# Experts' products on four 64 by 64 tiles, and half of tile 1's up product ahead of the mix of tile 2

### What is the reference?

```python
h = gelu(cond_128 @ W0 + b0); h = gelu(h @ W1 + b1)
att = softmax(h @ W2 + b2)                               # (32, 8)
agg_w = einsum('bk,koi->boi', att, weight[..., 0])       # (32, 64, 64)
agg_b = att @ bias_k
y = einsum('boi,bih->boh', agg_w, x) + agg_b[:, :, None] # x: (32, 64, 1024), float32
t = y.reshape(2048, 1024)[:, perm].reshape(2048, 16, 64)
t = gelu(einsum('bhd,hdm->bhm', t, up))                  # up: (16, 64, 256)
t = einsum('bhm,hmd->bhd', t, down).reshape(2048, 1024)[:, argsort(perm)]
out = x + t
```

### Which lines change?

`aggregate_rest` made each of its eight products over all 128 rows of the contraction, for a half of the output rows, with 192 columns. Now each is split in two over the 64 rows of each half of the contraction, which belong to outputs 0 to 7 and 8 to 15 of each group of 16, so a product has 96 columns and uses a 64 by 64 tile. The two halves land in two banks. ScalarE takes both banks in one copy instead of one copy for each. The small bias product gets `att_t` twice, so that it fills 64 columns of weights instead of 32. And tile 1's `up(r, 0)` is called before `mix(2)`.

```diff
--- before.py
+++ after.py
@@ -66,7 +66,7 @@
         inv_total = sb("inv_total", [B, 1])
         scale = sb("scale", [B, B])
         att_sel = sb("att_sel", [P, B, 16])
-        att_t = sb("att_t", [P, B])
+        att_t = sb("att_t", [P, 2 * B])
         mix_b_row = sb("mix_b_row", [B, CH])
         bias_terms = sb("bias_terms", [P, BQ, CH])
         ones = sb("ones", [P, P])
@@ -120,7 +120,8 @@
             return slice(i * DH, (i + 1) * DH)
 
         LOADS = [(0, 1), (1, 2), (2, 4), (4, CHUNKS)]
-        REST = (QT - 1) * PAIRS * 16
+        REST = (QT - 1) * PAIRS
+        OH = 16 // 2
 
         def natural_of(r):
 
@@ -140,9 +141,9 @@
 
             return ps[rows, HB + 1, 0:HALF].rearrange("p (n a o) -> p n a o", n=OB, o=16)
 
-        def aggregated_rest(rows, bank):
-
-            return ps[rows, YB + bank, 0:2 * REST].rearrange("p (n a o) -> p n a o", n=2, o=16)
+        def aggregated_rest(rows, h):
+
+            return ps[rows, YB + h, 0:REST * OB * OH].rearrange("p (a n o) -> p a n o", n=OB, o=OH)
 
         block = ctx.enter_context(nc.Block(no_gpsimd_drain=True))
 
@@ -301,12 +302,11 @@
             act.wait_ge(s_trans, 2)
             nc.scalar.activation(xp[:, 1, :, :], ps[:, HB + 2:HB + 4, 0:HALF], ACT.Copy).then_inc(s_xp, 1)
 
-            for bank in range(2):
-                act.wait_ge(s_aggw, 2 + bank)
-                nc.scalar.activation(
-                    mix_w[:, PAIRS:QT * PAIRS, bank * 32:(bank + 1) * 32].rearrange("p a (n o) -> p n a o", n=2),
-                    aggregated_rest(slice(0, P), bank), ACT.Copy).then_inc(s_mixw, 1)
-            nc.scalar.activation(mix_b_row[:, :], ps[0:B, YB, 2 * REST:2 * REST + CH], ACT.Copy).then_inc(s_bias_row, 1)
+            act.wait_ge(s_aggw, 2)
+            nc.scalar.activation(
+                mix_w[:, PAIRS:QT * PAIRS, :].rearrange("p a c -> p (a c)").rearrange("p (x h o) -> p h x o", h=2, o=OH),
+                ps[:, YB:YB + 2, 0:REST * OB * OH].rearrange("p h (x o) -> p h x o", o=OH), ACT.Copy).then_inc(s_mixw, 1)
+            nc.scalar.activation(mix_b_row[:, :], ps[0:B, YB, REST * OB * OH:REST * OB * OH + CH], ACT.Copy).then_inc(s_bias_row, 1)
 
             for r in range(TILES):
                 for c in range(MC):
@@ -409,7 +409,8 @@
             select(0, BQ)
             expert_biases()
             select(BQ, B)
-            nc.vector.tensor_copy(att_t[:, :], ps[:, HB, 192:192 + B]).then_inc(s_att_t, 1)
+            nc.vector.tensor_copy(att_t[:, :].rearrange("p (a b) -> p a b", a=2),
+                                  ps[:, HB, 192:192 + B].rearrange("p (a b) -> p a b", a=1).broadcast_to((P, 2, B))).then_inc(s_att_t, 1)
             take_t(0)
             for r in range(TILES):
                 final(r - 2, 0)
@@ -463,16 +464,16 @@
                 pe.wait_ge(s_sel, 2)
                 pe.wait_ge(s_att_t, 1)
                 pe.wait_ge(s_mixb[0], 1)
-                nc.tensor.matmul(ps[0:B, YB, 2 * REST:2 * REST + CH], att_t[half(0), :], cond[half(0), C_BK:C_BK + CH],
+                nc.tensor.matmul(ps[half(0), YB, REST * OB * OH:REST * OB * OH + CH], att_t[half(0), :], cond[half(0), C_BK:C_BK + CH],
                                  start=True, stop=True)
                 for n in range(OB):
-                    for odd in range(2):
-                        last = nc.tensor.matmul(
-                            aggregated_rest(half(odd), n // 2)[:, n % 2, :, :], cond[:, C_WK + n * CH:C_WK + (n + 1) * CH],
-                            att_sel[:, BQ:B, :].rearrange("p (a h) o -> p a h o", h=2)[:, :, odd, :],
-                            start=True, stop=True)
-                    if n % 2:
-                        last.then_inc(s_aggw, 1)
+                    for h in range(2):
+                        for odd in range(2):
+                            last = nc.tensor.matmul(
+                                aggregated_rest(half(odd), h)[:, :, n, :], cond[half(h), C_WK + n * CH:C_WK + (n + 1) * CH],
+                                att_sel[half(h), BQ + odd:B:2, h * OH:(h + 1) * OH],
+                                start=True, stop=True)
+                last.then_inc(s_aggw, 1)
 
             def bias_first():
 
@@ -495,7 +496,7 @@
                 if m % 2 == 0:
                     pe.wait_ge(s_x_nat[q][m // 2], 16)
                 if n == 0:
-                    pe.wait_ge(s_mixw, 3)
+                    pe.wait_ge(s_mixw, 2)
                 else:
                     pe.wait_ge(s_t_nat, n)
                 if r < TURNED - 1:
@@ -635,8 +636,12 @@
             trans(2)
             up(0, 1)
             for r in range(1, TILES - 1):
-                mix(r + 1)
-                up(r, 0)
+                if r == 1:
+                    up(r, 0)
+                    mix(r + 1)
+                else:
+                    mix(r + 1)
+                    up(r, 0)
                 up(r, 1)
                 trans(r + 2)
                 down(r - 1)
```

### What did one profiled run look like?

One profiled execution on the slowest core, in us unless ns is written; L12 is line 12 of the kernel. 1 busy time (PEld: TensorE's weight loads), 2 busy tenths in 40 slices (PEclk: granted clock), 3 DMA queues, 4 the chain that ended last, 5 costly groups with the idle time before them and its releaser, 6 DMA issues.

```text
span 151.8 us, 6169 instructions
## 1 busy us (share of the span) xinstructions
PE 145.4 (96%) x2799; PEld 68.9 (45%) x2799; DVE 79.4 (52%) x130; ACT 70.4 (46%) x79; POOL 62.6 (41%) x69
## 2 busy tenths in 40 slices
PE   6799999999999999999999999999999999999990
PEld 3374455455445444555456455564543333332240
DVE  2153365655566566556685576755643334444330
ACT  3775743335555433455423553245545555555530
POOL 2712715455543434553335523122345555552242
PEclk9999999999999999999999999999999999999999
DMA  4672989425637686558998777623044455444113
GB/s 112 167 186 77 280 273 321 158 94 168 230 104 229 233 259 201 184 201 252 253 250 242 257 209 182 245 73 133 13 143 140 138 172 176 140 138 140 71 69 138
DMA packets 12153, 26.75 MB, mean 176 GB/s; under 512 B 1632, under 2 KB 6112, under 8 KB 12128
## 3 DMA queue, kind: packets, MB, share of 16 engines
q0 software_dynamic: 5632, 18.88, 40.2%
q1 hardware_dynamic: 6352, 7.48, 15.5%
q10 hardware_dynamic: 144, 0.00, 0.1%
HBM read 15.86 MB, written 10.49 MB: 174 GB/s over the span
## 4 chain that ended last, share of the span: by engine, by line
PE 95%; ACT 1%; DVE 1%; POOL 1%; issue 0%
PE ps L588 36%; PE ps L611 34%; PE ps L559 8%; PE ps L537 6%; PE ps L509 2%; PE ps L620 2%; PE ps L431 2%; PE ps L470 1%; ACT L290 1%; PE ps L532 1%; POOL out L263 1%; PE ps L455 0%; PE ps L483 0%; ACT expd L290 0%; DVE busy L321 0%
## 5 line engine op out<-in xcount | busy, mean ns | idle before, releaser
L316 ACT ACTIVATE hid<-ps 128x1024 f32<-128x1024 f32 x64 | 62.1, 1021 | 70.4 <-PE ps L588 70.4
L588 PE MATMUL ps<-t,up_w 64*64 64x512 f32 x512 | 61.0, 590 | 0.0
L263 POOL DMA_INDIRECT out<-g,idx x32 | 31.1, 971 | 68.7 <-DVE g L401 66.4
L611 PE MATMUL ps<-hid,dn 64*64 64x512 f32 x480 | 58.9, 594 | 0.0
L401 DVE TENSOR_TENSOR g<-ps,g 128x512 f32<-128x512 f32 x60 | 41.3, 688 | 30.3 <-PE ps L611 29.9
L588 PEld LDWEIGHTS ps<-t,up_w 64*64 64x64 f32 x512 | 17.3, 134 | 22.3 <-issue 21.5
L359 DVE COPY xp<-ps 128x512 f32<-128x512 f32 x22 | 15.2, 691 | 21.4 <-PE ps L537 20.8
L611 PEld LDWEIGHTS ps<-hid,dn 64*64 64x64 f32 x480 | 14.8, 134 | 18.5 <-issue 9.6
L559 PEld LDWEIGHTS ps<-mix_w,xp 64*64 64x64 f32 x768 | 15.5, 134 | 12.9 <-issue 9.2
L537 PEld LDWEIGHTS ps<-cond,g 64*64 64x64 f32 x672 | 13.8, 134 | 11.6 <-issue 11.6
L373 DVE TENSOR_TENSOR t<-ps,mix_b 128x512 f32<-128x512 f32 x24 | 16.4, 681 | 3.9 <-PE ps L559 3.9
(11 more groups left out here) (49 smaller groups left out, 28.0 us busy)
## 6 DMA issues: line engine op xcount, KB each, us to landing
x_nat<-xn SPq DMA_DIRECT2D x4, 512.0 KB, 4.9
t_dram<-t_nat SPq DMA_DIRECT2D x8, 256.0 KB, 3.6
mix_b<-bias_dram SPq DMA_DIRECT2D x3, 256.0 KB, 5.0
up_w<-up_l SPq DMA_DIRECT2D x1, 512.0 KB, 5.7
dn<-down_l SPq DMA_DIRECT2D x1, 512.0 KB, 7.6
out<-g,idx POOLq DMA_INDIRECT x32
up_w<-up_l SPq DMA_DIRECT2D x2, 128.0 KB, 2.4
dn<-down_l SPq DMA_DIRECT2D x2, 128.0 KB, 3.6
```

The lines of the kernel that those rows point to most:

```text
L263: pool.indirect_dma_start(out=out, out_offset=bass.IndirectOffsetOnAxis(ap=idx[:, c, q:q + 1], axis=0), in_=g[:, c, q, :], in_offset=None) ...
L316: nc.scalar.activation(hid[:, r % 2, c, :, :], ps[:, HB + 2 * c:HB + 2 * c + 2, :], ACT.Gelu).then_inc(s_gelu, 1)
L588: last = nc.tensor.matmul(ps[half(j), HB + 2 * n + e, :], up_w[half(e), c, n * P + j * DH:n * P + (j + 1) * DH], t[half(e), r % T_RING, :] ...
L611: last = nc.tensor.matmul(ps[half(e), YB + i, :], dn[half(i), c, e, n, :], hid[half(i), r % 2, n, e, :], start=(n == 0), stop=(n == MC - 1))
```

### How fast was the old version?

| | before |
|---|---|
| time, median of 3 runs | 154.87 us (153.83 to 156.6) |
| profiled execution: its own time | 153.66 us |
| profiled execution: its span | 151.8 us |
| TensorE busy | 145.4 us, 96% of the span |
| VectorE, ScalarE, GpSimd busy | 79.4, 70.4, 62.6 us |
| TensorE's share of the chain of waits | 95% |
| granted TensorE clock | 1.00 |

### Faster or slower?

The edit saved 0.65% of the run time.

The kernel with the change takes 152.88 us (median of 22 runs, 152.82 to 154.23); the kernel before takes 153.69 us (median of 22 runs). Between the medians lie 0.81 us, 0.5%. The ratio, taken over all fast runs, those near 154 and 155 us among them, and not over the medians, is 0.9935, 95% interval 0.9912 to 0.9958: 0.65% faster, the interval being 0.4 to 0.9%. The 154.87 us known before was the median of three runs, 156.6, 153.83 and 154.87.

A forecast was written before the change was run, and what follows sets the result against it. The prediction took TensorE to bound the kernel and summed 0.76 us (products), 0.05 (wide bias product) and 0.14 (filled xp wait) to 0.95 us off 154.87, forecasting 153.9 us, range 152.8 to 155.3.

The forecast's parts named there:

- the base: The 154.87 us known before the change, from which the gain was taken; earlier runs spread from 153.83 to 156.6 us.
- TensorE bounds this kernel, so what the start saves moves every later tile: Whole kernel: TensorE busy 96% of the span, 95% of the chain; savings at the start should move later tiles equally.
- a shift in the order of transfers: Behind tile 3's stalled transposes: the order of transfers shifts too, part of the case leaving 155.3 us.
- The experts' and bias products give 0.76 + 0.05 us: Last three quarters' experts' products and bias product before them: new products remove 0.76 us, widened bias product may give 0.05.
- The wait for xp costs 0.14 us and is filled by the swap: Tile 2's mix waits for the copy of xp; half of tile 1's up product in between should fill 0.14 us.
- The single larger copy on ScalarE has over half a microsecond to spare before the first gelu: ScalarE before the first gelu: one copy replaces two of 0.49 us, with over half a microsecond to spare.
- the rival: Tile 3's transposes stall by the 0.69 us copy of tile 2's t, transfers shift, leaving 155.3 us; no separate chance given.
- The sum: Total gain from products, wide bias product and filled xp wait: 0.76 + 0.05 + 0.14 = 0.95 us.

### Why was the prediction right about the products and wrong about its base and the swap?

The prediction was 153.9 us, from 0.95 us of gain taken off the 154.87 us then known, with a range of 152.8 to 155.3; measured were 152.88 us, at the lower edge, against 153.69 for the kernel before on the same footing. Two of its steps failed: the base, and the swap of tile 1's up product and tile 2's mix, which cost time instead of bringing it.

The main cause of the outcome is the products on four 64 by 64 tiles. With them alone, in the old order of calls, the kernel took 152.73 us against 153.70 before, and its down products of tile 0 started 0.93 us earlier. The swap of the up product and the mix alone took 153.85 us against 153.70, and cost 0.19 us in its stretch of the chain.

- "TensorE bounds this kernel, so what the start saves moves every later tile": right. 0.72 us at 17.2 us were still 0.70 at the last products, 126 us later, so a shift in the order of transfers, which the prediction named as a danger, took at most 0.02 us.
- "The experts' and bias products give 0.76 + 0.05 us": right in kind, nearly in size. They went from 1.68 to 0.92 us, 0.76 together. The 0.69 us worked out from the mix's 64 columns came out as 0.72. Of the 0.76 the wide bias product brings 0.12: with it on 32 columns again, and all else as in the kernel with the products alone, the pair takes 1.04 us.
- Not foreseen: the mix of tile 1 right behind them went from 0.62 to 0.47 us, 0.15 more. The same 0.16 us stand behind tile 2's transposes (1.02 us for the eight records of the half up product there, 0.86 elsewhere), and go to 0 when those transposes are written for 64 by 64 tiles too, though the kernel then gains nothing (153.92 us), as its transposes take 0.69 us and its mix waits for xp. Nor did an input come late: what the mix of tile 1 needs in the kernel before was all out by 11.20 us, and its products began at 12.17. What the places share is the step from products on 128 by 64 or 64 by 128 tiles to products on 64 by 64. The Trainium skill, TensorEngine Tiling (Array Packing), section Tiling Modes, states that switching the mode drains the engine; the three differences, 0.15, 0.16 and (for the bias product on 64 by 32) 0.12 us, agree with it in sign and place. That it is a drain is not shown: no run here separates a drain from weight loads that come late.
- "The wait for xp costs 0.14 us and is filled by the swap": this step failed. The 0.16 us on the second half of tile 0's up product was read as a wait of the mix behind it. It belongs to the step in tile form ahead of it: with the mix moved away, the two halves take 1.88 us, still 0.16 over 1.72. An idle row of weight loads of 0.65 us ending in xp was there, but the mix's own piece on the chain was 0.46 us, its full speed. Where a mix did wait for xp, with tile 2's transposes rewritten, that piece was 0.64. What the swap did instead was to cost 0.19 us, since the transposes of tile 3 then waited for tile 2's t.
- "The single larger copy on ScalarE has over half a microsecond to spare before the first gelu": right in kind, a little short in size. It took 0.81 us, and with the small bias copy behind it ScalarE was idle 0.42 us before the gelu at 12.89.
- "At the strongest, the transposes of tile 3 stall by the 0.69 us of the copy of t": the rival named the right wait and gave it far too large a price. The copy overlaps the second half of the up product; what is left is the weight loads, which start at 16.45 with the products instead of 0.4 us ahead of them, 0.18 us. With only 384 or 256 of the 512 columns of tile 1's up product ahead of the mix, more work lies between, and the transposes are back at 0.46 us.
- The sum: 0.76 + 0.15 - 0.19 = 0.72 us, against 0.76 + 0.05 + 0.14 = 0.95. The terms that were wrong, 0.15 too little behind the products, and 0.05 and 0.33 too much for the products and the swap, partly cancelled, so the sum came nearer than its terms: that is luck.
- The base: this failed too, and it is what spoiled the number itself. The median of three runs was 154.87 us, with 153.83 as its lowest, while the profiled execution had taken 153.66, in plain sight in the table. 22 runs gave 153.69. Read against that, 153.9 us forecasts no gain, and the kernel gained 0.8 us. From 153.66 the same sum would have given 152.7 us. That 152.88 still fell inside the range is owed to the range's width, 2.5 us.

### What carries over to other kernels?

Where a kernel's products run on four small tiles, bring its odd ones into the same form: here 16 records of 192 columns on 128 by 64 tiles cost 1.45 us and 32 records of 96 columns on 64 by 64 tiles 0.72, and the products behind them start 0.15 us sooner as well. The form is worth nothing by itself, though: eight transposes rewritten as 32 records on the small tiles took 0.69 us instead of 0.46, the wait for the copy ahead of them included, and that kernel gained nothing. An idle row of weight loads is no loss as long as the products they serve take their full-speed time on the chain; before filling such a wait, check that, and count the work that is left between each producer and the stage that needs its result. And take as a base a time that the profiled execution confirms, not the median of three runs that lie 2.8 us apart.

### What did the runs show of the hardware?

TensorE can get out of step over its four 64 by 64 tiles, and that costs once, 0.31 us in two profiles and 0.03 in two others. In the kernel with 256 columns ahead of the mix, the weight loads of tile 2's down products in the timeline come as 7, 4, 4 and 1 instead of in fours and eights:

```profile
25.51 0.21 PEld L613 LDWEIGHTS ps<-hid,dn 64*64 64x64 f32 x7
...
26.79 0.13 PEld L613 LDWEIGHTS ps<-hid,dn 64*64 64x64 f32 x1 [0.21 <-issue]
```

On the chain the mix of tile 5 then takes 0.60 us, and the gelus of tile 4 come late:

```profile
24.49 1.94 ACT L316 ACTIVATE hid<-ps 128x1024 f32<-128x1024 f32 x2 [2.43 <-PE ps L589]
29.16 1.94 ACT L316 ACTIVATE hid<-ps 128x1024 f32<-128x1024 f32 x2 [2.73 <-PE ps L589]
```

ScalarE waits 2.73 us for them instead of 2.43, and the loss does not come again. The kernel with tile 2's transposes on 64 by 64 tiles does the same in its profile: tile 3's gelus start 0.19 us behind those of the kernel before (25.57 against 25.38 us), tile 4's 0.49 (30.24 against 29.75) and its last products 0.50 (144.76 against 144.26); this execution took 154.11 us. In the change itself and in the kernel with 384 columns ahead of the mix, the chain breaks into pieces of 30 and 14 or 15 records at the same place, and ScalarE waits 2.46 us there. No run isolates what starts it, or why it costs 0.31 us in one kernel and 0.03 in another; that one of the four tiles runs behind is read from the grouping of the loads alone.

TensorE's clock can rise 6 us later in one execution than in another. In the kernel with the narrow bias product, the profiled execution of 154.18 us has, in the timeline of TensorE:

```profile
5.36 2.10 PE L432 MATMUL ps<-busy 128*128 128x512 bf16 x5
...
9.63 1.13 PE L484 MATMUL ps<-bias_terms,ones 64*64 64x256 f32 x8
```

and the kernel with the wide bias product, at 152.64 us:

```profile
5.31 1.15 PE L432 MATMUL ps<-busy 128*128 128x512 bf16 x5
...
8.81 0.66 PE L484 MATMUL ps<-bias_terms,ones 64*64 64x256 f32 x8
```

The instructions are the same up to there.
